# A windowed-attention kernel with eight of sixteen heads' softmax on ScalarE, and the token shift moved by DMA

## What was changed

Four things. The scores of heads 8 to 15 are no longer subtracted and summed by VectorE: ScalarE takes `exp(score - max)` straight from PSUM, one head at a time (128 x 64), with the negated maximum as bias, and gives the row sum with it. The factor 8 moves from the exponential into the table for q. The shift into `xs` and `xs2` is done by DMA, issued by SyncE. The minus sign of the scaled mean is put on the mean by VectorE, and GpSimd has one operation less. In VectorE's slot, `ffn_residual` comes after `norm_stats` and `times_norms`, and the reciprocal of the sums stands by itself behind them.

```diff
                 for n in ("cols", "w1", "w2"):
                     load(0, n)
 
-            sync_part = Kept()
-            sync_part.load_first = load_first
-            dense.sync(sp, sync_part)
+            def shift(T):
+
+                it, t = tile_at(T)
+                base = (it % B) * S + 128 * t
+                c0 = W + 128 * t
+                skip = 1 if t == 0 else 0
+                if T == 0:
+                    sp.wait_ge(s_init, 1)
+                if it < B and t == 0:
+                    sp.wait_ge(dense.s_xF, it + 1)
+                if it >= B and t == 0:
+                    sp.wait_ge(f_free, fi["out", it - B] + 1)
+                if it >= 2:
+                    sp.wait_ge(g_full, gi["x", T - 2 * NT] + 1)
+                elif it == 1:
+                    sp.wait_ge(g_full, gi["qk", T - NT, 0] + 1)
+                sp.dma_start(xs[0:64, it % 2, c0:c0 + 128], x[0:64, base:base + 128]).then_inc(xs_moved[T % NT], 16)
+                sp.dma_start(xs[64:128, it % 2, c0 + skip:c0 + 128], x[64:128, base - 1 + skip:base + 127]).then_inc(xs_moved[T % NT], 16)
+
+            def shift2(it):
+                sp.wait_ge(o_free, oi["attn", it, 1] + 1)
+                if it == 0:
+                    sp.wait_ge(s_init, 4)
+                else:
+                    sp.wait_ge(f_full, fi["ln", it - 1] + 1)
+                base = (it % B) * S
+                sp.dma_start(xs2[0:64, :], x[0:64, base:base + S]).then_inc(xs2_moved, 16)
+                sp.dma_start(xs2[64:128, 1:S], x[64:128, base:base + S - 1]).then_inc(xs2_moved, 16)
+
             def earlier_inputs(T):
                 sp.wait_ge(g_free, gi["x", T] + 1)
                 if T == 0:
...
                 else:
                     sp.dma_start(xw[0:W, 0, 0, :], xw[0:W, 0, 1, :]).then_inc(xw_moved[T % 2], 16)
 
+            sync_part = Kept()
+            sync_part.load_first, sync_part.shift = load_first, shift
+            dense.sync(sp, sync_part)
             load_early(1)
+            shift(3)
+            shift(4)
             for T in range(NTILE):
+                if is_tile(T + AHEAD + 1):
+                    shift(T + AHEAD + 1)
                 layer = (T + AHEAD) // (NT * B) + 1
                 if (T + AHEAD) % (NT * B) == NT * B - 1 and layer < DEPTH:
                     for j in range(4):
                         load_qk_weights(layer, j)
                 earlier_inputs(T)
+                if T % NT == 2 and T >= NT + 2:
+                    shift2(T // NT - 1)
                 layer, t = (T + 3) // (NT * B) + 1, (T + 3) % (NT * B) - NT * (B - 1)
                 if t >= 0 and layer < DEPTH:
                     load_table(layer, t)
...
                 pool.wait_ge(var_done, it + 1)
                 nc.gpsimd.tensor_tensor(rstd[:], mv[:, :, 1], keep.half[:, 0:NT], ALU.pow).then_inc(rstd_done, 1)
                 pool.wait_ge(rstd_done, it + 1)
-                nc.gpsimd.tensor_tensor(nmr[:], mv[:, :, 0], rstd[:], ALU.mult).then_inc(shift_done, 1)
-                pool.wait_ge(shift_done, it + 1)
-                nc.gpsimd.tensor_scalar(nmr[:], nmr[:], -1.0, None, ALU.mult).then_inc(nmr_done, 1)
+                pool.wait_ge(neg_done, it + 1)
+                nc.gpsimd.tensor_tensor(nmr[:], mv[:, :, 0], rstd[:], ALU.mult).then_inc(nmr_done, 1)
 
             def last_rstd(b):
                 tiles = slice(NT * b, NT * b + NT)
...
                 act.wait_ge(g_full, n + 1)
                 return ps_g[n % NG]
 
-            def shift(T):
-
-                it, t = tile_at(T)
-                base = (it % B) * S + 128 * t
-                if it >= B:
-                    act.wait_ge(f_free, fi["out", it - B] + 1)
-                c0 = W + 128 * t
-                skip = 1 if t == 0 else 0
-                if T == 0:
-                    act.wait_ge(s_init, 1)
-                nc.scalar.copy(xs[0:64, it % 2, c0:c0 + 128], x[0:64, base:base + 128]).then_inc(xs_done, 1)
-                nc.scalar.copy(xs[64:128, it % 2, c0 + skip:c0 + 128], x[64:128, base - 1 + skip:base + 127]).then_inc(xs_done, 1)
-
-            def shift2(it):
-                act.wait_ge(o_free, oi["attn", it, 1] + 1)
-                base = (it % B) * S
-                nc.scalar.copy(xs2[0:64, :], x[0:64, base:base + S]).then_inc(xs2_done, 1)
-                nc.scalar.copy(xs2[64:128, 1:S], x[64:128, base:base + S - 1]).then_inc(xs2_done, 1)
-
             def take_value_weights(layer, part):
                 for e in range(2):
                     nc.scalar.copy(M[layer % 2][:, 8 * e + 4 * part:8 * e + 4 * part + 4, :],
...
 
             def seed_scores(T):
                 act.wait_ge(sub_done, T)
+                act.wait_ge(exp_done, 9 * T)
                 src = mask[:, 0 if T % NT == 0 else 1]
                 for e in range(2):
                     last = nc.scalar.copy(ps_s[:, e], src)
                 last.then_inc(seeded, 1)
 
-            def exps(T):
-                act.wait_ge(sub_done, T + 1)
-                nc.scalar.activation(P[:, T % 2], P[:, T % 2], ACT.Exp, scale=QK_SCALE).then_inc(exp_done, 1)
+            def exps(T, part):
+                if part == 0:
+                    act.wait_ge(sub_done, T + 1)
+                    nc.scalar.activation(P[:, T % 2, 0:8, :], P[:, T % 2, 0:8, :], ACT.Exp).then_inc(exp_done, 1)
+                    if T >= 2:
+                        act.wait_ge(rden_done, T - 1)
+                for h in range(8 + 4 * part, 12 + 4 * part):
+                    nc.scalar.activation(P[:, T % 2, h, :], ps_s[:, 1, h - 8, :], ACT.Exp, bias=neg_max[:, T % 2, h:h + 1],
+                                         accum_out=den[:, T % 2, h:h + 1]).then_inc(exp_done, 1)
 
             def take_z(T, w):
                 _, t = tile_at(T)
...
                         take_qk(T + AHEAD, j)
                     if is_tile(T + 1):
                         take_qkT(T + 1, j)
-                    if j == 1:
-                        if is_tile(T):
-                            exps(T)
-                        if gates is not None:
-                            take_xnT(gates)
+                    if j in (1, 2) and is_tile(T):
+                        exps(T, j - 1)
+                    if j == 1 and gates is not None:
+                        take_xnT(gates)
                 if is_tile(T):
                     take_x(T)
                 if is_tile(T) and is_tile(T + 1):
...
             def maxima(T):
                 s = ps_s[:].rearrange("p e j k -> p (e j) k")
                 dve.wait_ge(s_full, T + 1)
-                nc.vector.tensor_reduce(ss_max[:], s, AX.X, ALU.max).then_inc(max_done, 1)
+                if T >= 2:
+                    dve.wait_ge(exp_done, 9 * (T - 1))
+                nc.vector.tensor_reduce(neg_max[:, T % 2], s, AX.X, ALU.max, negate=True).then_inc(max_done, 1)
                 dve.wait_ge(max_done, T + 1)
                 if T >= 2:
                     dve.wait_ge(pt_done, T - 1)
-                nc.vector.tensor_tensor(P[:, T % 2], s, each(ss_max[:]).broadcast_to([128, H, 2 * W]), ALU.subtract).then_inc(sub_done, 1)
+                nc.vector.tensor_tensor(P[:, T % 2, 0:8], ps_s[:, 0], each(neg_max[:, T % 2, 0:8]).broadcast_to([128, 8, 2 * W]), ALU.add).then_inc(sub_done, 1)
 
             def sums(T):
-                dve.wait_ge(exp_done, T + 1)
-                nc.vector.tensor_reduce(den[:], P[:, T % 2], AX.X, ALU.add).then_inc(den_done, 1)
+                dve.wait_ge(exp_done, 9 * T + 1)
+                nc.vector.tensor_reduce(den[:, T % 2, 0:8], P[:, T % 2, 0:8], AX.X, ALU.add).then_inc(den_done, 1)
+
+            def invert_sums(T):
                 dve.wait_ge(den_done, T + 1)
-                nc.vector.reciprocal(rden[:, T % 2], den[:]).then_inc(rden_done, 1)
+                dve.wait_ge(exp_done, 9 * (T + 1))
+                if T >= 2:
+                    dve.wait_ge(norm_done, T - 1)
+                nc.vector.reciprocal(rden[:, T % 2], den[:, T % 2]).then_inc(rden_done, 1)
 
             def transpose_p(T):
                 dve.wait_ge(norm_done, T + 1)
...
                     nc.vector.bn_aggr(mv[:, t, :], stats[:, t, :]).then_inc(mv_done, 1)
                 dve.wait_ge(mv_done, NT * (it + 1))
                 nc.vector.tensor_scalar(mv[:, :, 1], mv[:, :, 1], EPS, None, ALU.add).then_inc(var_done, 1)
+                nc.vector.tensor_scalar(mv[:, :, 0], mv[:, :, 0], -1.0, None, ALU.mult).then_inc(neg_done, 1)
 
             def hidden(it, k):
                 m = FC[k]
...
                     sums(T)
                 if T == NTILE + 2:
                     norm_stats(NIT - 1)
+                if ffn_at("ln", T) not in (None, NIT - 1):
+                    norm_stats(ffn_at("ln", T))
+                if is_tile(T + 2):
+                    times_norms(T + 2)
                 if ffn_at("out", T) is not None:
                     if T == NORM_SLOTS[2]:
                         last_normalise(2)
                     ffn_residual(ffn_at("out", T))
```

(42 more changed lines are left out.)

## The computation

```python
def shift_tokens(t):                       # second half of the features comes from the token before
    a, s = jnp.split(t, 2, -1)
    s = jnp.pad(s, ((0, 0), (1, 0), (0, 0)))[:, :-1]
    return jnp.concatenate([a, s], -1)

def attn_layer(x, Wqkv, qs, ksc, Wo):
    q, k, v = heads(x @ Wqkv)
    q, k = l2norm(q) * qs, l2norm(k) * ksc
    q = q * cos * scale + rotate_half(q) * sin * scale
    k = k * cos / scale + rotate_half(k) * sin / scale
    sim = einsum(windows(q), look_back(windows(k))) * QK_SCALE     # QK_SCALE = 8
    attn = softmax(where(mask, -big, sim), -1)                     # 32 queries x 64 keys
    return einsum(attn, look_back(windows(v))) @ Wo

def ffn_layer(x, g, bln, W1, b1, W2, b2):
    a, gate = jnp.split((layernorm(x) * g + bln) @ W1 + b1, 2, -1)
    return a * gelu(gate) @ W2 + b2

x = layernorm(x + dense_attention(x))
y = x
for i in range(6):
    y = attn_layer(shift_tokens(y), ...) + y
    y = ffn_layer(shift_tokens(y), ...) + y
return layernorm(x + y)
```

## Where the time went without the edit

| | before |
|---|---|
| median of 3 runs | 1899.45 us (1898.88 to 1899.91) |
| profiled execution: time; span | 1896.29 us; 1894.3 us |
| PE, TensorE matmuls, busy over the span | 1747.2 us (92%) |
| DVE, VectorE | 1713.4 us (90%) |
| ACT, ScalarE | 1408.2 us (74%) |
| POOL, GpSimd | 1245.2 us (66%) |
| DMA queue that the kernel uses | 7.7% of 16 engines |
| ScalarE's `xs` copies of one tile (64 x 128 each), 900 to 1188 us | mean 281 and 295 ns |
| ScalarE's `xs2` copies of one sequence (64 x 512, 64 x 511) | mean 617 and 616 ns |
| four `xn` activations (128 x 128) in a row, from 967.26 us | 1.51 us together |
| one `mv<-mv` operation of VectorE on 128 x 4 | mean 170 ns |
| VectorE's `maxima` of one tile (reduction of 128 x 1024) | mean 1217 ns |

### Profiler output for the unedited kernel

One profiled execution on the slowest core, in us unless ns is written; L12 is line 12 of the kernel. 1 busy time (PEld: TensorE's weight loads), 2 busy tenths in 40 slices (PEclk: granted clock), 3 DMA queues, 4 the chain that ended last, 5 costly groups with the idle time before them and its releaser, 6 DMA issues.

```text
span 1894.3 us, 48747 instructions
## 1 busy us (share of the span) xinstructions
PE 1747.2 (92%) x19866; PEld 1002.8 (53%) x19866; DVE 1713.4 (90%) x1751; ACT 1408.2 (74%) x2603; POOL 1245.2 (66%) x916
## 2 busy tenths in 40 slices
PE   7999997688999999999999999999999999999886
PEld 2233322355656566556555655565556555655553
DVE  6787976899999999999999999999999999999954
ACT  0465665588888788878887888788878887888742
POOL 3011114799787778887778777778777788777731
PEclk8699998799999999999999999999999999999999
DMA  5111110000100000100001000010000010000000
GB/s 162 59 52 53 58 41 19 4 7 6 34 12 31 6 18 8 37 31 6 14 9 37 22 18 6 18 33 11 31 6 18 8 37 6 6 15 9 6 6 23
DMA packets 42501, 46.53 MB, mean 25 GB/s; under 512 B 7552, under 2 KB 34432, under 8 KB 42288
## 3 DMA queue, kind: packets, MB, share of 16 engines
q1 hardware_dynamic: 42288, 43.50, 7.7%
HBM read 32.80 MB, written 4.39 MB: 20 GB/s over the span
## 4 chain that ended last, share of the span: by engine, by line
PE 42%; DVE 33%; POOL 10%; issue 7%; ACT 7%; DMA 1%; SPq 0%; DVEq 0%; POOLq 0%; ACTq 0%
DVE rot L1475 6%; PE ps_g L1098 6%; DVE ss L1453 5%; PE ps_g L1142 5%; PE ps_o L1154 5%; PE ps_g L1184 4%; DVE rcos L1461 4%; PE ps_s L1129 4%; POOL rstd L1012 3%; PE ps_f L1194 3%; PE ps_s L364 3%; DVE PT L1447 3%; PE ps_o L381 3%; DVE ss_max L1431 3%; PE ps_g L359 3%
## 5 line engine op out<-in xcount | busy, mean ns | idle before, releaser
L983 POOL TENSOR_TENSOR rsin<-qk,scaled_tab 128x1024 f32<-128x1024 f32 x192 | 456.3, 2400 | 25.9 <-issue 25.9
L1098 PE MATMUL ps_g<-wqk,xs 128*128 128x512 f32 x768 | 415.5, 624 | 31.5 <-ACT qk L1291 11.2
L1154 PE MATMUL ps_o<-zT,M 128*128 128x256 f32 x1536 | 348.2, 380 | 0.0
L1154 PEld LDWEIGHTS ps_o<-zT,M 128*128 128x128 f32 x1536 | 289.4, 190 | 70.4 <-issue 29.0
L1336 ACT COPY zT<-ps_g 128x512 f32<-128x512 f32 x384 | 197.2, 600 | 166.5 <-PE ps_g L1142 165.9
L1107 PEld LDWEIGHTS ps_g<-ident,rot 128*128 128x128 f32 x1536 | 195.7, 144 | 212.2 <-issue 159.1
L1007 POOL TENSOR_TENSOR Pl<-Pl,rden_l 128x1024 f32<-128x1024 f32 x96 | 184.6, 1923 | 114.7 <-DVE rcos L1468 102.0
L1291 ACT COPY qk<-ps_g 128x512 f32<-128x512 f32 x376 | 223.9, 596 | 44.4 <-PE ps_g L1098 37.0
L1107 PE MATMUL ps_g<-ident,rot 128*128 128x128 f32 x1536 | 235.6, 278 | 2.8 <-ACT xnT L1349 2.3
L1461 DVE TENSOR_TENSOR rcos<-qk,scaled_tab 128x2048 f32<-128x2048 f32 x96 | 225.8, 2352 | 9.9
L1475 DVE TENSOR_TENSOR rot<-rcos,rn 128x2048 f32<-128x2048 f32 x96 | 234.2, 2440 | 0.4 <-issue 0.3
(11 more groups left out here) (145 smaller groups left out, 2863.9 us busy)
## 6 DMA issues: line engine op xcount, KB each, us to landing
wqk<-in_wqk SPq DMA_DIRECT2D x24, 256.0 KB, 3.0
Q<-q_parts SPq DMA_DIRECT2D x48, 96.0 KB
K<-k_parts SPq DMA_DIRECT2D x48, 96.0 KB
xw<-xw SPq DMA_DIRECT2D x96, 48.0 KB, 1.8
wvT<-in_wvT SPq DMA_DIRECT2D x6, 512.0 KB, 4.3
wo<-in_wo SPq DMA_DIRECT2D x6, 512.0 KB, 4.9
scaled_tab<-in_tab SPq DMA_DIRECT2D x24, 128.0 KB, 2.1
w<-in_w SPq DMA_DIRECT2D x6, 341.0 KB, 3.2
```

What stands on the lines that cost most here:

```text
L983: nc.gpsimd.tensor_tensor(r4[:, :, :, e, :], n4[:, :, :, 1 - e, :], sin[:, :, :, e, :].broadcast_to([128, 2, H, DH // 2]), ALU.mult).then_ ...
L1098: nc.tensor.matmul(bank_g("qk", T, j)[:], xs[:, it % 2, W + 128 * t:W + 128 * t + 128], wqk[:, S * j:S * j + S], start=True, stop=True).th ...
L1154: last = nc.tensor.matmul(ps_o[:, 0:256], M[(it // B) % 2][:, h, :], zT[:, h, 256 * half:256 * half + 256], start=h == 0, stop=h == H - 1)
```

## Measured

The kernel needs nearly the same time, 0.5% more.

The changed kernel takes 1903.81 us (median of 6 runs, 1903.48 to 1911.44); the kernel before takes 1897.39 us (median of 6, 1892.95 to 1899.91). The ratio, formed over the runs of both, is 1.005, 95% interval 1.0031 to 1.0069; the quotient of the two medians is 1.003. The profiled execution took 1903.48 us, its span is 1901.5 us.

A forecast was written before the change was run, and what follows sets the result against it. VectorE (15.4 us a slot) and TensorE (15.2) were taken to bound the kernel together; half of some 0.8 us, 0.35 us over some 92 slots, is 32 us: 1899.45 - 32 gives about 1868 us, range 1835 to 1925 us.

The forecast's parts named there:

- VectorE's relief: On VectorE, half of the subtraction (1.224 us) and of the sum (1.177 us) go, about 1.2 us a slot, to about 14.2 us.
- ScalarE's load: ScalarE loses shift copies and part of the old exponential, gains eight exponentials, and rises by some 1.0 us to 14.3 us a slot.
- the forecast's own terms: On ScalarE: shift copies of 0.28 and 0.30 us, 0.62 twice every fourth slot, 0.45 us of exponential off; eight of 0.28 on.
- The step that failed: With ScalarE still under TensorE, about half of 0.8 us is gained: 0.35 us a slot over some 92 slots, 32 us.
- TensorE's 0.8 us a slot: The most that can be had per slot before TensorE alone, busy 15.2 of 16.0 us, is the limit.
- the danger: On ScalarE, the new exponentials sit among the copies that free TensorE's banks; no size given.
- The waits in the gate slots: TensorE waits 7.8 us in four feed-forward gate slots for ScalarE's copies, behind ScalarE's 9.0 us in five for GpSimd's scaled mean.
- The way to a slower kernel: Sums cost 0.2 us more per exponential; ScalarE needs 15.9 us, slot 16.3 us, time about 1925 us; chance of slower 0.34.

## Looking back

### Why the forecast of a gain was wrong

The main cause: eight exponentials of 64 elements, with their sums, stand on ScalarE between the copies that free TensorE's four shared PSUM banks, and make TensorE wait there. With the same instructions behind the last of those copies the kernel took 1858.89 us, ratio 0.9809 to the kernel before, in place of 1903.81 us and 1.005. The rest of the change, run without the new softmax, is a gain of 1.7% that this hides. (A slot is the repeating work for one tile of 128 tokens, some 15.9 us; in every fourth ScalarE also takes the gates of a feed-forward; the slots without them are called plain.)

1. VectorE's relief was forecast at 1.2 us a slot and came to about that. Half of the subtraction went from 1.224 to 0.691 us, half of the sum from 1.177 to 0.644 us: 1.07 us. It was worth something in the gate slots: with all sixteen heads the old way ScalarE stood 17.1 us, in 17 slots of 600 to 1700 us, before VectorE's subtraction, and TensorE 21.2 us behind the copy that follows. With the new way that wait of ScalarE is gone. On balance the new softmax still gave nothing that can be measured: with all heads the old way and the rest of the change in place the kernel took 1863.59 us (ratio 0.9829, 0.9804 to 0.9853); with the new way behind the last bank copy 0.9809 (0.9777 to 0.9841), and the intervals overlap. TensorE is busy for 277.8 of 288 us in the latter.

2. ScalarE's load was forecast to rise by 1.0 us to 14.3 us a slot (the forecast's own terms, 0.58 + 0.31 + 0.45 us off and 8 x 0.28 us on, give 0.9 us). It did: 257.1 us in 288 us, in slots of 15.9 us on average, is 14.2 us. An exponential with bias and sum took 0.29 us from start to start, for 0.28 us forecast. The sizes were right.

   The Trainium skill, "ScalarE: Activation LUTs", section "What ACT_TABLE_LOAD costs", gives an activation with a per-partition bias about 280 ns and 0.833 ns an element, of which some 93 ns overlap with the one before; for 64 elements that would be an estimate of 0.24 us from start to start. The trace of the kernel without sums shows 0.197 us, and this measurement decides.

3. The step that failed is the one from load to time: that ScalarE, "still under TensorE", would leave half of TensorE's 0.8 us a slot as gain. The forecast named the danger, that the exponentials sit among the copies that free the banks, and gave it no price. The runs showed one of 45 us for the place alone (1903.81 against 1858.89 us). Most of it could be worked out before, with the forecast's own 0.28 us for 0.29. The old exponential took 0.96 us from start to start at that place. The new block takes 0.53 us for the lower heads and then twice 4 x 0.29 us: 1.69 us stand ahead of the copy that the transpose of x waits for, 0.7 us more than before, and 2.85 us, 1.9 us more, ahead of the copy that the value weights and the gates wait for. TensorE needs 1.30 us for each pair of projection and transpose against 0.96 us of ScalarE's two copies, so with four banks ScalarE wins back only some 0.34 us a pair. TensorE's matmul waited 0.33 us at the transpose of x in plain slots, its weight load 0.56 us, and 1.48 us more in slots with value weights. In slots with a gate it waited 0.49 us for a copy of qk, which the kernel with the old softmax does not show; a wait of 0.5 to 0.9 us behind the copy of the normalised inputs stands there too, but in the kernel with the old softmax it is 0.5 to 1.6 us, so it is not the price of the exponentials alone.

4. The waits in the gate slots, put down to the scaled mean on GpSimd, were right and worth more than was given: with the sign on GpSimd and VectorE's old order the kernel took 1923.38 us, so the two together bring 16 to 20 us; every other gate slot fell from 19.18 to 17.86 us. Which of the two brings how much was not run. Putting the shift back on ScalarE cost 24 us, to 1927.35 us. Both gains stand in the changed kernel, and the new softmax costs 40 us against them: 1903.81 less 1863.59 us, 0.42 us a slot. These three were each measured with the other two in place and need not add up.

5. The way to a slower kernel was told with the wrong mechanism, so that it is luck if its side came out. It asked for 0.2 us more for giving the sum out of each exponential, so that ScalarE's total reached 15.9 us a slot. The read of the accumulator was there, with rows of 0.27 us on average, but took 0.09 us each from the engine; without any sums on ScalarE the kernel took 1882.97 us, ratio 0.9936. So the sums are 21 us of the 40, net of the longer sum on VectorE, and the result came at a total of 14.2 us, below TensorE's: by the place, not by a full ScalarE.

6. The change pays back some time outside the repeating slots. Between the starts of slots 8 and 88 the profiled execution after took 13.7 us more than the one before, but over the whole span only 7.2 us more: the first scores began 3.8 us later (349.6 for 345.8 us), slots 0 to 7 took 1.0 us less, and the time from slot 88 to the end was 9.3 us less. What shortens the end was not looked into. The later first scores stand in a profile in which the granted clock of the stretch from 180 to 300 us was 0.91 for 0.97, means over its two levels (1 is 2.4 GHz, 0.5 is 1.2 GHz), at nearly the same busy time of TensorE (115 and 114 of 120 us); in the other kernels that were run it was 0.96 to 0.97 and the first scores came between 341.6 and 348.2 us. That is a difference of single executions and is not explained here.

### What to carry to other kernels

An engine that empties buffers for another has two loads: the total of its slot, and the stretch from the first to the last release. Work that nobody waits for soon goes behind the last release, and not right ahead of the first; price a new block against the lead that the emptying engine has at that place, with so many buffers, and not against its idle time. That is shown here for this kernel and its four banks; another number of banks was not run. And run the parts of a change alone: here two good parts (16 to 20 and 24 us) hid behind one that cost 40 us, and moving that one by a few lines gave 45 us.

### What the hardware showed that was not expected

An activation that gives its sum out is followed by an instruction of its own that reads the accumulator. Its row reads 0.19 to 0.38 us, 0.27 us on average in the stretch of 900 to 1188 us, but the pair takes 0.29 us from start to start, 0.09 us more than the activation of 64 elements without it (0.197 us). Rows of short instructions on ScalarE overlap, so their durations may not be added: 144 activations at 0.373 us and 144 reads at 0.266 us make 92 us by their rows, and 144 x 0.29 = 42 us by their starts.
